# Start-up work placed in another order, eleven chunks handled in two pieces, and a last self term behind the last chunk

### Which function is being tuned?

```python
h = jnp.maximum(_layernorm(x, axis=-1), 0.0)
neigh = adj @ h
out = x + h @ W[:, :128].T + neigh @ W[:, 128:].T + b
```

### What does the change do?

Chunks 0 to 10 (before: 0 and 1) are cast, subtracted and multiplied in two pieces of 1024 columns, each with its own semaphore step; the h_lo matmuls stay together. The load of x for tiles 4 to 7 is issued ahead of chunk 1 instead of ahead of chunk 3, and DVE takes their statistics one tile at a time between the pieces of chunks 0 and 1, and no longer behind chunks 1 and 2. Later loads of x, statistics and inversions have new places. The full-precision h of tile 1 is written behind both casts of chunk 1. Tiles 4 to 7 are one part of h_hi and h_lo instead of two, and the normalising of each early part is spread over two chunks. The six small matmuls of the last self term go behind the last chunk; they stood ahead of it.

```diff
 BATCHES = [(0, 4), (4, 8), (8, 12), (12, 16)] + [(a, a + 8) for a in range(16, TILES, 8)]
-GATHER = {1: (4, 6), 2: (6, 8), 6: (8, 10), 10: (10, 12), 14: (12, 14), 17: (14, 16)}
-GATHER.update({20 + 2 * n: (16 + 2 * n, 18 + 2 * n) for n in range(4)})
+
+GATHER = {7: (8, 9), 8: (9, 11), 9: (11, 12), 14: (12, 13), 15: (13, 14), 17: (14, 16)}
+GATHER.update({23: (16, 17), 24: (17, 18), 25: (18, 20), 26: (20, 22), 27: (22, 24)})
 for first in range(24, TILES, 8):
     GATHER.update({2 * first - 19 + 2 * n: (first + n, first + n + 1) for n in range(8)})
-GATHERED = {i: max(c for c, (a, b) in GATHER.items() if b <= BATCHES[i][1]) for i in range(1, len(BATCHES))}
-INVERT_AT = {i: c + (2 if i < 4 else 1) for i, c in GATHERED.items()}
-X_AT = {3: 1, 6: 2, 12: 3, 18: 4} | {2 * BATCHES[i][0] - 21: i for i in range(5, len(BATCHES))}
-
-PARTS = [(0, 1), (1, 2), (2, 4), (4, 6), (6, 8)] + [(a, a + PER) for a in range(8, TILES, PER)]
+GATHERED = {i: max(c for c, (a, b) in GATHER.items() if b <= BATCHES[i][1]) for i in range(2, len(BATCHES))}
+INVERT_AT = {1: 4, 2: 12, 3: 19, 4: 29} | {i: GATHERED[i] + 1 for i in range(5, len(BATCHES))}
+X_AT = {1: 1, 8: 2, 16: 3, 23: 4} | {2 * BATCHES[i][0] - 21: i for i in range(5, len(BATCHES))}
+
+PARTS = [(0, 1), (1, 2), (2, 4)] + [(a, a + PER) for a in range(4, TILES, PER)]
 AHEAD = 2 * PER
+
+NORMAL_AT = {t: 2 * a - 2 if a < 4 * PER and t < (a + b) // 2 else 2 * a - 1 for a, b in PARTS[2:] for t in range(a, b)}
 
 NORMS_AT = 122
 CONSTS_AT = 60
 
-HALVED = 2
+HALVED = 11
+
+
+def pieces(c):
+
+    return ((0, 2), (2, 4)) if c < HALVED else ((0, 4),)
...
+            def cast(c, first, last):
+                part = slice(first * BANK, last * BANK)
                 act.wait_ge(raw_loaded[c % RAW], loads(c))
                 if c >= HI:
                     act.wait_ge(chunk_used, c - HI + 1)
-                nc.scalar.copy(a_hi[:, c % HI, :], raw[:, c % RAW, :]).then_inc(hi_ready, 1)
+                nc.scalar.copy(a_hi[:, c % HI, part], raw[:, c % RAW, part]).then_inc(hi_ready, 1)
...
+            def high_of(t):
+                act.wait_ge(norm_ready, 1)
+                normal(h_hi[:, t, :], t).then_inc(h_hi_ready, 1)
+
+            def full_of(t):
+                act.wait_ge(norm_ready, 1)
+                normal(h[:, t, :], t).then_inc(h_ready, 1)
+
+            def normalise(t, k):
                 a, b = PARTS[k]
-                place = slice(a % AHEAD, a % AHEAD + b - a)
-                i = [n for n, (first, last) in enumerate(BATCHES) if first <= a < last][0]
-                act.wait_ge(norm_ready, i + 1)
-                if b > AHEAD:
-
-                    act.wait_ge(h_lo_ready, sum(last <= b - AHEAD for _, last in PARTS))
-                if b - a == 1:
-                    normal(h_hi[:, a, :], a).then_inc(h_hi_ready, 1)
-                    normal(h[:, a, :], a).then_inc(h_ready, 1)
-                else:
-                    for t in range(a, b):
-                        mm = normal(h[:, t % AHEAD, :], t)
+                if t == a:
+                    act.wait_ge(norm_ready, 1 + [n for n, (first, last) in enumerate(BATCHES) if first <= a < last][0])
+                    if b > AHEAD:
+
+                        act.wait_ge(h_lo_ready, sum(last <= b - AHEAD for _, last in PARTS))
+                mm = normal(h[:, t % AHEAD, :], t)
+                if t == b - 1:
                     mm.then_inc(h_ready, 1)
                     act.wait_ge(h_ready, k + 1)
-                    nc.scalar.copy(h_hi[:, a:b, :], h[:, place, :]).then_inc(h_hi_ready, 1)
+                    nc.scalar.copy(h_hi[:, a:b, :], h[:, a % AHEAD:a % AHEAD + b - a, :]).then_inc(h_hi_ready, 1)
...
             root(0)
-            split_half(0)
-            normalise(0)
-            split_half(1)
-            split_half(2)
-            normalise(1)
-            split_half(3)
-            for c in range(HALVED, CHUNKS):
-                split_hi(c)
+            cast(0, 0, 2)
+            high_of(0)
+            full_of(0)
+            cast(0, 2, 4)
+            high_of(1)
+            cast(1, 0, 2)
+            cast(1, 2, 4)
+            full_of(1)
+            for c in range(2, CHUNKS):
+                for first, last in pieces(c):
+                    cast(c, first, last)
                 for i in range(1, len(BATCHES)):
                     if c == INVERT_AT[i]:
                         root(i)
                 for k, (a, b) in enumerate(PARTS):
-                    if k >= 2 and c == max(2, 2 * a - 2):
-                        normalise(k)
+                    for t in range(a, b):
+                        if c == NORMAL_AT.get(t):
+                            normalise(t, k)
...
+            def low(c, first, last):
+                part = slice(first * BANK, last * BANK)
+
+                dve.wait_ge(hi_ready, count(c) - (last < PER))
+                if c == 1:
+
+                    dve.wait_ge(warmed, 1)
+                elif c >= LO:
                     dve.wait_ge(chunk_used, c - LO + 1)
-                nc.vector.tensor_tensor(a_lo[:, c % LO, :], raw[:, c % RAW, :], a_hi[:, c % HI, :].bitcast(F32),
-                                        ALU.subtract).then_inc(lo_ready, 1)
-
-            def half_lo(n):
-                c, half = n // 2, slice(n % 2 * CHUNK // 2, (n % 2 + 1) * CHUNK // 2)
-                dve.wait_ge(hi_ready, n + 1)
-                if n == 2:
-
-                    dve.wait_ge(warmed, 1)
-                nc.vector.tensor_tensor(a_lo[:, c, half], raw[:, c, half], a_hi[:, c, half].bitcast(F32),
+                nc.vector.tensor_tensor(a_lo[:, c % LO, part], raw[:, c % RAW, part], a_hi[:, c % HI, part].bitcast(F32),
                                         ALU.subtract).then_inc(lo_ready, 1)
...
             dve.wait_ge(x_loaded[0], 16)
-            gather(*BATCHES[0])
+            gather(0, 4)
             add_eps(0)
             invert(0)
-            half_lo(0)
+            dve.wait_ge(x_loaded[1], 16)
+            gather(4, 5)
+            low(0, 0, 2)
             normalised_lo(0)
-            half_lo(1)
-            half_lo(2)
+            gather(5, 6)
+            low(0, 2, 4)
+            gather(6, 7)
+            low(1, 0, 2)
+            low(1, 2, 4)
+            gather(7, 8)
+            add_eps(1)
             normalised_lo(1)
-            half_lo(3)
-            for c in range(1, CHUNKS):
-                if c >= HALVED:
-                    split_lo(c)
+            for c in range(2, CHUNKS):
+                for first, last in pieces(c):
+                    low(c, first, last)
                 if c in GATHER:
                     a, b = GATHER[c]
-                    for i in range(1, len(BATCHES)):
+                    for i in range(2, len(BATCHES)):
                         if a == BATCHES[i][0]:
                             dve.wait_ge(x_loaded[i], 16)
                     gather(a, b)
                 for i in range(1, len(BATCHES)):
-                    if c == GATHERED[i]:
+                    if c == GATHERED.get(i):
                         add_eps(i)
                     if c == INVERT_AT[i]:
                         invert(i)
                 for k, (a, b) in enumerate(PARTS):
-                    if k >= 2 and c == max(2, 2 * a - 1 - (a == 2)):
+                    if k >= 2 and c == 2 * a - 1:
                         normalised_lo(k)
...
-            def high(c, terms):
-                for n, (tile, bank, first, _) in enumerate(terms):
-                    nc.tensor.matmul(bank[:], h_hi[:, tile, :], a_hi[:, c % HI, n * BANK:(n + 1) * BANK],
-                                     start=first, stop=False)
+            def products(c, terms):
+                for first, last in pieces(c):
+                    pe.wait_ge(hi_ready, count(c) - (last < PER))
+                    for n in range(first, last):
+                        tile, bank, start, _ = terms[n]
+                        nc.tensor.matmul(bank[:], h_hi[:, tile, :], a_hi[:, c % HI, n * BANK:(n + 1) * BANK],
+                                         start=start, stop=False)
                 for n, (tile, bank, _, _) in enumerate(terms):
                     nc.tensor.matmul(bank[:], h_lo[:, tile, :], a_hi[:, c % HI, n * BANK:(n + 1) * BANK],
                                      start=False, stop=False)
-
-            def low(c, terms):
-                pe.wait_ge(lo_ready, count(c))
-                for n, (tile, bank, _, last) in enumerate(terms):
-                    mm = nc.tensor.matmul(bank[:], h_hi[:, tile, :], a_lo[:, c % LO, n * BANK:(n + 1) * BANK],
-                                          start=False, stop=last)
+                for first, last in pieces(c):
+                    pe.wait_ge(lo_ready, count(c) - (last < PER))
+                    for n in range(first, last):
+                        tile, bank, _, stop = terms[n]
+                        mm = nc.tensor.matmul(bank[:], h_hi[:, tile, :], a_lo[:, c % LO, n * BANK:(n + 1) * BANK],
```

(58 more changed lines are left out.)

### What did one profiled run look like?

One profiled execution on the slowest core, in us unless ns is written; L12 is line 12 of the kernel. 1 busy time (PEld: TensorE's weight loads), 2 busy tenths in 40 slices (PEclk: granted clock), 3 DMA queues, 4 the chain that ended last, 5 costly groups with the idle time before them and its releaser, 6 DMA issues.

```text
span 732.7 us, 8329 instructions
## 1 busy us (share of the span) xinstructions
PE 726.3 (99%) x3185; PEld 597.9 (82%) x3185; DVE 671.1 (92%) x547; ACT 541.5 (74%) x386; POOL 57.5 (8%) x35
## 2 busy tenths in 40 slices
PE   8999999999999999999999999999999999999998
PEld 6778888888888888888888888888888888888886
DVE  7999999999999999998899998999999999999985
ACT  7788777887778788777777666677666776667663
POOL 0000000000000000001020220112202122021200
PEclk9999999999999999999999999999999999999999
DMA  9999999999999999998999999999999999999991
GB/s 372 418 420 420 404 405 414 376 411 413 368 420 388 407 398 392 379 394 323 422 420 391 402 384 393 382 378 410 371 392 385 381 399 378 386 412 380 370 384 47
DMA packets 42919, 281.82 MB, mean 385 GB/s; under 512 B 5280, under 2 KB 5792, under 8 KB 10112
## 3 DMA queue, kind: packets, MB, share of 16 engines
q1 hardware_dynamic: 41680, 277.37, 95.4%
q0 software_dynamic: 1200, 3.93, 1.3%
HBM read 277.02 MB, written 4.26 MB: 384 GB/s over the span
## 4 chain that ended last, share of the span: by engine, by line
PE 96%; DVE 1%; ACT 1%; DMA 1%; issue 0%; SPq 0%; ACTq 0%
PE bank L464 31%; PE bank L455 31%; PE bank L458 31%; DVE a_lo L319 1%; DMA raw<-adj_in 1%; ACT a_hi L235 1%; PE bank L492 0%; PE bank L475 0%; PE bank L494 0%; PE bank L477 0%; PE bank L493 0%; PE bank L476 0%; ACT a_hi L241 0%; DVE a_lo L328 0%; DVE strip_sb L447 0%
## 5 line engine op out<-in xcount | busy, mean ns | idle before, releaser
L319 DVE TENSOR_TENSOR a_lo<-raw,a_hi 128x2048 fp32r<-128x2048 f32 x254 | 584.2, 2314 | 46.3 <-PE bank L464 30.4
L241 ACT CAST a_hi<-raw 128x2048 fp32r<-128x2048 f32 x254 | 484.8, 1916 | 169.4 <-PE bank L464 132.4
L464 PE MATMUL bank<-a_lo,h_hi 128*128 128x512 f32 x1020 | 273.5, 390 | 0.6 <-DVE a_lo L319 0.6
L455 PE MATMUL bank<-a_hi,h_hi 128*128 128x512 f32 x1016 | 271.6, 389 | 0.0
L458 PE MATMUL bank<-a_hi,h_lo 128*128 128x512 f32 x1016 | 271.6, 389 | 0.0
L464 PEld LDWEIGHTS bank<-a_lo,h_hi 128*128 128x128 f32 x1020 | 190.8, 188 | 42.4 <-DVE a_lo L319 3.3
L458 PEld LDWEIGHTS bank<-a_hi,h_lo 128*128 128x128 f32 x1016 | 190.7, 188 | 39.6
L455 PEld LDWEIGHTS bank<-a_hi,h_hi 128*128 128x128 f32 x1016 | 190.7, 188 | 39.6
L221 POOL PARTITION_BROADCAST base<-base x16 | 48.8, 3052 | 448.5 <-DMA base<-norms 337.4
L249 ACT ACTIVATE h<-base,shift,rstd 128x128 f32<-128x128 f32 x64 | 26.6, 484 | 0.0
L228 POOL DMA_DIRECT2D out<-strip_sb x15 | 8.5, 568 | 199.3 <-DVE strip_sb L400 199.3
(11 more groups left out here) (52 smaller groups left out, 108.8 us busy)
## 6 DMA issues: line engine op xcount, KB each, us to landing
raw<-adj_in SPq DMA_DIRECT2D x256, 1024.0 KB, 7.4
strip_sb<-x_t_in SPq DMA_DIRECT2D x16, 256.0 KB, 7.1
out<-strip_sb POOLq DMA_DIRECT2D x15, 256.0 KB, 6.7
base<-x_in SPq DMA_DIRECT2D x6, 512.0 KB, 8.7
base<-x_in SPq DMA_DIRECT2D x4, 256.0 KB, 9.3
base<-norms SPq DMA_DIRECT2D x16, 4.0 KB
out<-strip_sb SPq DMA_DIRECT2D x2, 128.0 KB, 1.8
w<-w_t_in SPq DMA_DIRECT2D x2, 64.0 KB, 6.1
```

Of the source, the lines that this page charges most:

```text
L241: nc.scalar.copy(a_hi[:, c % HI, :], raw[:, c % RAW, :]).then_inc(hi_ready, 1)
L319: nc.vector.tensor_tensor(a_lo[:, c % LO, :], raw[:, c % RAW, :], a_hi[:, c % HI, :].bitcast(F32), ALU.subtract).then_inc(lo_ready, 1)
L455: nc.tensor.matmul(bank[:], h_hi[:, tile, :], a_hi[:, c % HI, n * BANK:(n + 1) * BANK], start=first, stop=False)
L464: mm = nc.tensor.matmul(bank[:], h_hi[:, tile, :], a_lo[:, c % LO, n * BANK:(n + 1) * BANK], start=False, stop=last)
```

### What were the times without the change?

| | before |
|---|---|
| median of 3 runs | 735.36 us (734.82 to 735.54) |
| profiled execution, its own time | 734.65 us |
| its span | 732.7 us |
| PE busy | 726.3 us, 99% |
| DVE busy | 671.1 us, 92% |
| ACT busy | 541.5 us, 74% |
| granted TensorE clock | 1.00 |
| DMA | 281.82 MB, mean 385 GB/s |

### What was predicted before the run?

TensorE was taken to bound the kernel, busy for 99% of the span, so only idle time at its two ends could be won: 735.36 - 0.6 (end) - 0.1 (start) = 734.7 us, range 733.7 to 735.7 us.

### Faster or slower?

Run time stayed within half a per cent, down by 0.21%.

| | before | after |
|---|---|---|
| median of 14 runs | 734.72 us (734.25 to 735.54) | 733.25 us (732.71 to 734.16) |
| ratio | | 0.9979, 95% interval 0.9972 to 0.9986 |
| span of the profiled execution | 732.7 us | 730.7 us |
| PE busy | 726.3 us | 724.5 us |
| DVE busy | 671.1 us | 673.1 us |

The kernel became 1.47 us faster, 0.2%. The forecast was 734.7 us with a range of 733.7 to 735.7 us. The profiled execution of the changed kernel was the fastest of its 14 (732.71 us), so the two traces differ by more than the medians, 1.94 us.

A forecast was written before the change was run, and what follows sets the result against it.

The forecast's parts named there:

- The end: Last self term moved behind the last chunk fills ScalarE's copy, so the projection starts 0.6 us earlier.
- The start: TensorE's 0.6 us wait for a_lo may go, a new like wait comes: gain 0.1 us, between +0.6 and -0.8 us.
- The rival: VectorE limits chunks 2 to 10 (1.6 us), x delays chunk 1 by 0.6 us: 737.0 us; slower by over 0.2%: 0.06.
- The time before: Starting time of the unchanged kernel, 735.36 us, from which the gains of 0.6 and 0.1 us were subtracted.

### Why was the prediction wrong?

**The main cause.** TensorE bounds the kernel, and the change took away idle time of TensorE at both ends: with the start-up change a_lo (raw - a_hi, made by VectorE for each chunk) comes late less often in the first 34 chunks, which is worth 0.93 us timed alone, and the last self term runs beside ScalarE's copy of the sum, which is worth 0.73 us timed alone. Together they measured 1.47 us.

**The end was right.** I held that the last self term, moved behind the last chunk, would fill the time in which ScalarE copies the sum, and win 0.6 us. With that edit alone the kernel took 733.87 us against 734.60 us, 0.73 us less, and the path from the last chunk but one to the projection went from 6.81 to 6.15 us, 0.66 us less.

**The start was mis-sized, and this is the step that failed.** I wrote that "some of the old wait goes and a new one of like size comes: a gain of 0.1 us". With the start-up change alone the kernel took 733.67 us against 734.60 us, 0.93 us less (0.4 to 1.6 us by the interval of the ratio); the timelines of before and after give 0.97 us. The sign was right and a new loss did come, but the old one was larger than I took it to be: 1.64 us in chunks 2 to 33 before and 0.86 us after, 0.35 us of it (0.14 us before) at chunk 11, the first chunk handled whole. Two readings led to the 0.1 us:

- I took 0.6 us as all that TensorE lost for late a_lo, from a row of two waits of TensorE. By the pace of the chunks, 2.72 us from one to the next when nothing is late, it lost 0.70 us at chunk 3 and 0.94 us more in chunks 9 to 16. At chunk 15 the waits of TensorE show 0.15 us, the weight load 0.57 us and the pace 0.46 us. The matmul ends are modelled, so a late one is partly hidden in a busy TensorE. (A second trace of the same start lost 1.31 us, with 0.4 us in that row.)
- I charged two pieces with 2 x 1.23 - 2.28 = 0.18 us more than a whole chunk, 1.6 us over nine chunks. The next subtraction starts before the last one ends: in the changed kernel six pieces ran in 6.90 us, which is (6.90 - 1.22) / 5 = 1.136 us from one to the next. With the new order and whole chunks, three of them in a row ran in 6.70 us, 2.205 us from one to the next. So a chunk in pieces costs 2.272 - 2.205 = 0.07 us more, 0.6 us in all. The Trainium skill (Perfetto Trace Analysis, Optimizing Scalar/DVE Operations) puts the fixed cost of a VectorE operation on SBUF at about 60 ns of engine time and says that the profiled latency is about twice that, as its second half overlaps the next instruction. The trace agrees with the first figure: by the starts it is 0.07 us. By the lengths it is 0.18 us, more than twice 60 ns.

**The rival fell, but for one part.** It was that VectorE becomes the limit in chunks 2 to 10 and that the earlier load of x delays the chunks by 0.6 us, for 737.0 us. With chunks 2 to 10 in pieces and nothing else changed, the kernel lost at most 0.05 us in chunks 4 to 10 and took 734.76 us against 734.60 us. The load of x ahead of chunk 1 did not delay the first matmul on real data, which came between 7.55 and 7.71 us in four kernels with it and between 7.50 and 7.70 us in four without. But it did delay the transfer of chunk 2, which landed between 11.66 and 11.91 us with it and between 11.02 and 11.15 us without. In the two kernels with that load in which chunk 2 is whole, TensorE lost 0.55 and 0.54 us at chunk 2; in the two in which it is in pieces, 0.08 and 0.03 us. With the new order and whole chunks, VectorE's own small work ended at the same time as the cast of that chunk (13.60 and 13.61 us), so it is not shown how much of the 0.55 us is the transfer's.

**Where the gain of the start comes from.** No single edit that was tried alone holds it. Taking the statistics of tiles 4 to 7 early, and nothing else, turned the loss of 0.70 us at chunk 3 into 0.54 us at chunk 2 and 0.31 us at chunk 3; pieces alone took 0.30 us at chunk 3 and gave back 0.33 us at chunk 11, the first whole chunk; spreading the normalising of tiles 8 to 11 over two chunks took away 0.46 us at chunk 15 and added 0.23 us at chunk 28. None of the three won anything that the timing could show, and the 0.15 to 0.17 us of each in the timeline is less than the 0.3 us by which two traces of the same start differ. The whole new order of the small work won 0.88 us in the timeline and 0.56 us timed, with an interval that just reaches no gain.

One reason why losses come back is the transfer of the chunks, which an earlier TensorE does not hurry. With the new order and whole chunks TensorE came to chunk 9 0.28 us sooner, but the chunk landed at 31.08 us, against 31.12 us before, and 0.41 us were lost at chunks 9 and 10. In the changed kernel the cast of chunk 11 waited 0.49 us for its transfer, VectorE 0.46 us for the cast, and TensorE lost 0.35 us.

The same Trainium skill section says that splitting instructions may let work finish sooner where VectorE is not saturated but causes bubbles elsewhere. The trace agrees: on top of the new order the pieces took the loss at chunk 2 from 0.55 to 0.03 us, and alone they took that at chunk 3 from 0.70 to 0.40 us. As a whole the pieces on top of the order are worth 0.37 us by the medians (734.04 to 733.67 us), which is less than either interval is wide, and nothing by the timeline (0.88 and 0.86 us): what they win at chunks 2, 9 and 10 they lose at chunks 11, 13 and 30. Whether they are worth anything stays open.

**The time before was too high.** I started from 735.36 us, the median of three runs; over 14 runs it is 734.72 us. That is 0.64 us of the 1.45 us between forecast and result, and it has nothing to do with the change; the rest, 0.81 us, is the start, 0.93 us for 0.1 us, nearly alone. From 734.72 us the same gains would have given 734.0 us. With the end and the start as measured, the chance of faster by over 0.2%, which I gave as 0.12, should have been about even.

### What carries over to other kernels?

Measure what a busy TensorE loses by the distance between its like instructions, and by the waits of its weight loads, not by its rows of waits: here these showed 0.6 us where 1.64 us were lost. Take more than one trace of a kernel before you believe a few tenths: two of the same start differed by 0.3 us. Price a split by the distance from start to start of instructions in a row. Where several small jobs share the engines that feed TensorE, one moved alone often only moves the loss to the next chunk; look for the next late instruction before you count the gain, and for the transfer behind it, which does not come sooner because the engine does, and put work that needs nothing new into the wait at the very end.

### What did the runs show that was not expected?

In two profiled executions a chunk came late in the middle of the kernel. In the kernel with nothing but the early statistics, ScalarE waited 3.83 us for raw:

```profile
329.24 0.59 SPq L207 DMA_DIRECT2D norms<-shift  x1
...
337.83 5.01 SPq L182 DMA_DIRECT2D raw<-adj_in  x5
...
342.67 1.91 ACT L245 CAST a_hi<-raw 128x2048 fp32r<-128x2048 f32 x1 [3.83 <-DMA raw<-adj_in]
...
346.96 0.77 PEld L480 LDWEIGHTS bank<-a_lo,h_hi 128*128 128x128 f32 x4 [0.54 <-DVE a_lo L335]
```

TensorE lost 1.31 us between 344 and 354 us, and this execution took 735.99 us, 1.07 us over the median of its kernel. In the kernel with nothing but chunks 2 to 10 in pieces it was 3.12 us of waiting, 0.71 us lost, and 735.51 us for a median of 734.76 us. The edits of these two kernels end long before. What the trace shows is a step that all the kernels have: behind chunk 122 SyncE stores the norms (rstd and shift) and waits until both stores have landed before it issues the next chunk's transfer. Before, in the same place:

```profile
329.34 0.43 SPq L199 DMA_DIRECT2D norms<-shift  x1
...
336.59 6.36 SPq L174 DMA_DIRECT2D raw<-adj_in  x5
...
341.50 1.91 ACT L241 CAST a_hi<-raw 128x2048 fp32r<-128x2048 f32 x1 [2.55 <-DMA raw<-adj_in]
```

The second store took 6.50 us to land before, 7.09 us with the pieces alone and 7.84 us with the early statistics alone; the next chunk's transfer was issued 0.75 us later each time (336.59, 337.11 and 337.83 us), and ScalarE waited 2.55, 3.12 and 3.83 us for it. With 2.55 us TensorE lost nothing, with the other two it did. Why the store took longer, and why chunk 125, at which half and more of the loss stands, landed late as well, is not known. One execution can so differ by as much as the whole effect of this change, which is why the losses above were compared by stretches, and even a stretch by 0.3 us.
